# A metaformer layer on eight cores: W_proj's extra columns made on GpSimd, and a reordered fill

### What is the reference?

```python
# per core: one image, 1024 tokens of 384 channels; 12 heads of 32
qkv = layernorm(x) @ W_qkv
attn = softmax(q @ k.T * scale)                       # per head, 1024 x 1024
gw = softmax((q @ gp.T) / softplus(t))                # per head, 1024 x 20
attn = attn * (gw @ gw.T)
attn = attn / (attn.sum(over queries) + 1e-8)
x = x + (attn @ v) @ W_proj
h = gelu(layernorm(x) @ kron(c_fc_1, c_fc_2).T)       # c_fc_1 1536 x 32, c_fc_2 1 x 12
x = x + h @ kron(c_proj_1, c_proj_2).T
```

### What was edited?

- The 32 extra columns of W_proj are no longer made by TensorE from a transposed copy of W_proj in step 13. GpSimd multiplies and adds them in seven instructions before step 0, with VectorE's sums for the centring. The transposed W_proj and the block form of c_fc_2 are not loaded; c_fc_2 and W_proj are loaded before the later heads' W_qkv.
- Two tiles of scores are direct instead of three. The first head's q is stacked in two halves, the first of them before k; the fourth head's stacking moves to step 13.
- The first half of the first logits is made, taken, exponentiated and summed before step 0, the other half in steps 0 to 3.
- The remainder of fc1, two GpSimd instructions before step 0, moves to steps 0 and 9. The side work of steps 3 to 13 is laid out anew, and the stacking of g comes before the load of the row sums.

```diff
-DIRECT = 3
+DIRECT = 2
...
 SIDE = [
-    ("v", 0, 0, over(0, 3)), ("g", 0, 0, (4,)), ("g", 0, 1, (5,)), ("q", 1, 0, over(6, 2)),
-    ("lse", 0, 0, (8,)), ("v", 0, 1, over(8, 3)), ("q", 1, 1, over(11, 2)), ("m", 0, 0, (13,)), ("logit", 1, 0, (14,)), ("logit", 1, 1, (16,)),
+    ("v", 0, 0, over(0, 3)), ("g", 0, 0, (3,)), ("v", 0, 1, over(3, 2)), ("g", 0, 1, (5,)),
+    ("q", 1, 0, over(5, 3)), ("lse", 0, 0, (8,)), ("q", 1, 1, over(8, 5)), ("logit", 1, 0, (14,)), ("logit", 1, 1, (16,)),
...
-CENTRE_AT = 7
+W_PART_STEPS, FC1_AT = 7, 9
...
+        f2_sum, f2_mean = sb("f2_sum", [P, 1]), sb("f2_mean", [P, 1])
+        w_sum, w_mean = sb("w_sum", [P, KC]), sb("w_mean", [P, KC])
...
+        w_work = attn_flat[:, 0:3 * TOK]
+        w_blocks = w_work[:, 0:KC * DIM].rearrange("p (k j i) -> p k j i", k=KC, i=KIN)
+        w_rows = w_work[:, 0:KC * DIM].rearrange("p (a i) -> p a i", i=KIN)
+        w_halves = w_work[:, KC * DIM:KC * DIM + 6 * KC * KRON].rearrange("p (a i) -> p a i", i=6)
+        w_thirds = w_work[:, KC * DIM + 6 * KC * KRON:KC * DIM + 9 * KC * KRON].rearrange("p (a i) -> p a i", i=3)
+        w_pair = w_work[:, KC * DIM + 9 * KC * KRON:KC * DIM + 10 * KC * KRON]
...
+        def stacked_by(hd):
+
+            g, h = divmod(hd, HG)
+            return 6 * 16 * (g + 1) - (3 * 16 if h == 0 else 0)
...
             sp.dma_start(fc1_raw, fc1).then_inc(fc1_in, 16)
+            sp.dma_start(f2_s[:, :], fc2).then_inc(wproj_in, 16)
+            sp.dma_start(wproj[:, :, 0:DIM], w_proj).then_inc(wproj_in, 16)
             sp.dma_start(wqkv[:, 1:GROUPS, :, :, :], w_qkv[:, 1:GROUPS, :, :, :]).then_inc(qkv_in, 16)
-            for dst, src in ((f2_s[:, :], fc2), (f2_blocks[:, :, :], fc2_blocks), (w_proj_t_raw, w_proj_t),
-                             (wproj[:, :, 0:DIM], w_proj), (w_last[:, 0:DIM], w_proj_last), (p1_s[:, :, :], p1),
+            for dst, src in ((w_last[:, 0:DIM], w_proj_last), (p1_s[:, :, :], p1),
                              (p2_s[:, :], p2_blocks)):
                 sp.dma_start(dst, src).then_inc(weights_in, 16)
...
-                wait_taken(sp, "m", 0, 0)
+                sp.wait_ge(wide_ok, 1)
...
-            sp.wait_ge(qk0_hi, qk0_count("k", 1))
-            stack_k(0, (0, 2))
-            sp.wait_ge(qk0_lo, qk0_count("k", 1))
-            stack_k(0, (1,))
-            sp.wait_ge(qk0_hi, qk0_count("q", 1))
-            stack_q(0, (0, 1))
-            sp.wait_ge(qk0_lo, qk0_count("q", 1))
-            stack_q(0, (2,))
-            for hd in range(1, HG):
+            def stack_first_q(half, signal):
+
+                cols = slice(half * CH, (half + 1) * CH)
+                sp.wait_ge(qk0_hi, qk0_count("q", half))
+                for r, part in enumerate((q_hi, q_hi, q_lo)):
+                    if part is q_lo:
+                        sp.wait_ge(qk0_lo, qk0_count("q", half))
+                    sp.dma_start(q_st[HEAD_DIM * r:HEAD_DIM * (r + 1), 0, cols].bitcast(F32),
+                                 part[rows_of(0), cols].bitcast(F32)).then_inc(signal, 16)
+
+            def stack_both(hd):
                 stack_q(hd)
                 stack_k(hd)
+
+            stack_first_q(0, first_in)
+            sp.wait_ge(qk0_hi, qk0_count("k", 1))
+            stack((k_hi, k_lo, k_hi), k_st, rows_of(0), 0, first_in, (0, 2))
+            sp.wait_ge(qk0_lo, qk0_count("k", 1))
+            stack((k_hi, k_lo, k_hi), k_st, rows_of(0), 0, first_in, (1,))
+            stack_first_q(1, stacked[0])
+            for hd in (1, 2):
+                stack_both(hd)
...
-                jobs.append((max(split_step("g", g, PIECES - 1) + 1.5,
+                jobs.append((max(split_step("g", g, PIECES - 1) + (1.5 if g > 0 else 1.1),
...
-            jobs.append((side_done("m", 0, 0) + 1.3, load_last, 0))
+            jobs.append((LAG + 0.4, load_last, 0))
+            jobs.append((LAG + 0.2, stack_both, HG - 1))
...
-            rest_of_fc1(1)
-            rest_of_fc1(3)
-            pool.wait_ge(fc1_ok, 3)
...
+            def w_part(n):
+
+                if n == 0:
+                    pool.wait_ge(wproj_in, 16 * 2)
+                    pool.wait_ge(xt_mm, TT)
+                    pool.tensor_tensor(w_blocks, wproj[:, :, 0:DIM].rearrange("p k (j i) -> p k j i", i=KIN),
+                                       f2_s[:, :].unsqueeze(1).unsqueeze(1).broadcast_to([P, KC, KRON, KIN]),
+                                       ALU.mult).then_inc(w_part_step, 1)
+                    return
+                pool.wait_ge(w_part_step, n)
+                m = wproj[:, :, DIM:WIDE]
+                if n == 1:
+                    pool.tensor_tensor(w_halves, w_rows[:, :, 0:6], w_rows[:, :, 6:12], ALU.add).then_inc(w_part_step, 1)
+                elif n == 2:
+                    pool.tensor_tensor(w_thirds, w_halves[:, :, 0:3], w_halves[:, :, 3:6], ALU.add).then_inc(w_part_step, 1)
+                elif n == 3:
+                    pool.tensor_tensor(w_pair, w_thirds[:, :, 0], w_thirds[:, :, 1], ALU.add).then_inc(w_part_step, 1)
+                elif n == 4:
+                    pool.tensor_tensor(m, w_pair.rearrange("p (k j) -> p k j", k=KC),
+                                       w_thirds[:, :, 2].rearrange("p (k j) -> p k j", k=KC), ALU.add).then_inc(w_part_step, 1)
+                elif n == 5:
+                    pool.wait_ge(centred_ok, 3)
+                    pool.tensor_tensor(w_mean[:, :], w_sum[:, :], f2_mean[:, :].broadcast_to([P, KC]),
+                                       ALU.mult).then_inc(w_part_step, 1)
+                else:
+                    pool.tensor_tensor(m, m, w_mean[:, :].unsqueeze(2).broadcast_to([P, KC, KRON]),
+                                       ALU.subtract).then_inc(wide_ok, 1)
+
+            def weigh_g(g, these):
+
+                n = these.stop - these.start
+                pool.tensor_tensor(gw[:, these, 0:GP_NUM], gw[:, these, 0:GP_NUM],
+                                   grec[:, these].unsqueeze(2).broadcast_to([P, n, GP_NUM]), ALU.mult).then_inc(g_ok, 1)
...
+            for n in range(W_PART_STEPS):
+                w_part(n)
...
+                if s == 0:
+                    pool.wait_ge(g_rec, 1)
+                    weigh_g(0, slice(0, NT // 2))
+                    pool.wait_ge(g_ok, 1)
+                    rest_of_fc1(1)
+                    pool.wait_ge(fc1_ok, 2)
+                if s == FC1_AT:
+                    pool.wait_ge(g_split, 1)
+                    rest_of_fc1(3)
+                    pool.wait_ge(fc1_ok, 3)
                 if s in GW_NORM:
                     g = GW_NORM.index(s)
-                    pool.wait_ge(g_rec, g + 1)
-                    pool.tensor_tensor(gw[:, :, 0:GP_NUM], gw[:, :, 0:GP_NUM],
-                                       grec[:, :].unsqueeze(2).broadcast_to([P, NT, GP_NUM]), ALU.mult).then_inc(g_ok, 1)
+                    pool.wait_ge(g_rec, g + 2)
+                    weigh_g(g, slice(NT // 2 if g == 0 else 0, NT))
...
-            take_qk0("k", 1)
-            take_qk0("q", 1)
-            take_q0_whole(1)
             act.wait_ge(t_dve, 1)
             act.activation(tpar[:, 2:3], tpar[:, 1:2], ACT.Exp).then_inc(t_exp, 1)
             act.wait_ge(t_exp, 1)
             act.activation(tpar[:, 3:4], tpar[:, 2:3], ACT.Ln, bias=1.0).then_inc(t_act, 1)
+            take_qk0("k", 1)
+
+            def exp_g(these):
+                act.activation(gw[:, these, 0:GP_NUM], gw[:, these, 0:GP_NUM], ACT.Exp, scale=tpar[:, 6:7]).then_inc(g_exp, 1)
+
+            act.wait_ge(logit0_ok, 1)
+            act.wait_ge(t_dve, 4)
+            exp_g(slice(0, NT // 2))
+            take_qk0("q", 1)
+            take_q0_whole(1)
...
-                elif what == "m":
-                    act.copy(wproj[:, :, DIM:WIDE],
-                             side_ps[:, 0:KC * KRON].rearrange("p (k j) -> p k j", j=KRON)).then_inc(done, 1)
...
+                    act.wait_ge(wide_ok, 1)
+                    act.wait_ge(xt_mm, TT)
+                if j == 3:
+
                     act.wait_ge(fc1_ok, 3)
-                    act.wait_ge(xt_mm, TT)
...
             direct_scores(0, 0)
             qk0("q", 4)
-            direct_scores(0, 1).then_inc(s_mm, 1)
+            direct_scores(1, 0)
+            pe.wait_ge(gp_in, 16)
+            pe.wait_ge(qk0_lo, qk0_count("k", 1))
+            logits(0, 0, LOGIT_BANKS[0]).then_inc(logit0_mm, 1)
             qk0("q", 6)
-            for s in (1, 2):
-                direct_scores(s, 0)
+            for s in range(DIRECT):
                 direct_scores(s, 1).then_inc(s_mm, 1)
-            pe.wait_ge(gp_in, 16)
-            for part in range(NC):
-
-                pe.wait_ge(q0_whole, part + 1)
-                pe.wait_ge(qk0_lo, len(QK0) - 1 + part)
-                logits(0, part, LOGIT_BANKS[part]).then_inc(logit0_mm, 1)
...
-                        pe.wait_ge(g_ok, g + 1)
+                        pe.wait_ge(g_ok, g + 1 if g == 0 else g + 2)
+                    elif g == 0:
+                        pe.wait_ge(g_ok, 2)
...
```

(108 more changed lines are left out.)

### What did one profiled run look like?

The page is one execution under the profiler, slowest core; times in us unless marked ns, Lnnn a source line. Parts: engine busy times, 40 slices in busy tenths (PEclk is TensorE's granted clock), DMA queues, the critical chain, the costliest instruction groups (busy, mean ns, idle before and its releaser), DMA issues.

```text
span 339.3 us, 6269 instructions; the slowest of 8 cores (334.8 to 339.3 us)
## 1 busy us (share of the span) xinstructions
PE 322.5 (95%) x2062; PEld 212.7 (63%) x2062; DVE 268.6 (79%) x510; ACT 255.5 (75%) x396; POOL 164.6 (49%) x376
## 2 busy tenths in 40 slices
PE   7998989999999999999999989999999999999895
PEld 6877878656666566666665655756656655544662
DVE  3527785998899999889889889899999986655732
ACT  2325598778889989888887879899999985641782
POOL 4481170454673675347566446745543445452300
PEclk9997699999999999999999999999999999997999
DMA  7799708014008344530420734047040030000022
GB/s 195 176 298 251 175 11 180 4 31 109 18 9 180 72 100 97 120 85 1 96 60 1 170 79 99 15 112 177 11 93 18 16 94 4 15 2 12 1 86 102
DMA packets 14290, 28.62 MB, mean 84 GB/s; under 512 B 4370, under 2 KB 9138, under 8 KB 14130
## 3 DMA queue, kind: packets, MB, share of 16 engines
q1 hardware_dynamic: 13250, 26.92, 32.8%
q10 hardware_dynamic: 1008, 1.30, 1.4%
HBM read 6.08 MB, written 1.57 MB: 23 GB/s over the span
## 4 chain that ended last, share of the span: by engine, by line
PE 70%; DVE 11%; issue 6%; ACT 5%; DMA 4%; SPq 2%; POOL 1%; DVEq 0%; ACTq 0%; POOLq 0%
PE ps L968 12%; PE ps L930 11%; PE ps L949 11%; PE ps L996 11%; DVE neg_s L1201 5%; PE ps L869 5%; DVE attn L1220 4%; PE ps L877 4%; PE ps L786 3%; ACT neg_s L709 2%; PE ps L1060 2%; DMA q_st<-q_lo 2%; PE ps L1072 2%; PE ps L1086 2%; PE ps L1030 2%
## 5 line engine op out<-in xcount | busy, mean ns | idle before, releaser
L1220 DVE CUSTOM_DVE_ANT_0 attn<-ps,attn 128x1024 f32<-128x1024 f32 x96 | 117.1, 1220 | 28.3 <-PE ps L968 26.1
L709 ACT ACTIVATE neg_s<-neg_s,neg_max 128x1024 f32<-128x1024 f32 x96 | 110.5, 1152 | 27.8 <-DVE neg_s L1201 25.4
L1201 DVE TENSOR_SCALAR_CACHE_REDUCE neg_s<-ps 128x1024 f32<-128x1024 f32 x96 | 116.4, 1215 | 4.3 <-PE ps L930 4.3
L698 ACT ACTIVATE attn<-ps 128x1024 f32<-128x1024 f32 x96 | 97.5, 1016 | 9.5 <-PE ps L949 9.0
L564 POOL TENSOR_TENSOR crec<-csum,minus_one 128x1 f32<-128x1 f32 x96 | 52.8, 550 | 83.4 <-DVE csum L1220 83.2
L968 PE MATMUL ps<-gb_st,ga_st 96*128 96x512 f32 x192 | 70.6, 449 | 0.8 <-DVE csum L1220 0.6
L930 PE MATMUL ps<-k_st,q_st 96*128 96x512 f32 x186 | 64.7, 430 | 4.7 <-DVE neg_s L1201 3.5
L949 PE MATMUL ps<-q_st,k_st 98*128 98x512 f32 x192 | 63.0, 409 | 1.8 <-DVE csum L1220 1.5
L996 PE MATMUL ps<-attn,vc 128*32 128x256 f32 x768 | 51.8, 385 | 0.4 <-POOL vc L573 0.4
L930 PEld LDWEIGHTS ps<-k_st,q_st 96*128 96x128 f32 x186 | 31.3, 193 | 24.6 <-DVE neg_s L1201 19.8
L949 PEld LDWEIGHTS ps<-q_st,k_st 98*128 98x128 f32 x192 | 33.8, 189 | 17.7 <-ACT attn L698 8.7
(11 more groups left out here) (116 smaller groups left out, 339.0 us busy)
## 6 DMA issues: line engine op xcount, KB each, us to landing
k_st<-k_hi SPq DMA_DIRECT2D x24, 128.0 KB, 2.4
q_st<-q_hi SPq DMA_DIRECT2D x24, 128.0 KB, 2.3
ga_st<-g_hi SPq DMA_DIRECT2D x24, 128.0 KB, 2.3
gb_st<-g_hi SPq DMA_DIRECT2D x24, 128.0 KB, 2.4
k_st<-k_lo SPq DMA_DIRECT2D x12, 128.0 KB, 2.5
q_st<-q_lo SPq DMA_DIRECT2D x12, 128.0 KB, 2.5
ga_st<-g_lo SPq DMA_DIRECT2D x12, 128.0 KB, 2.3
gb_st<-g_lo SPq DMA_DIRECT2D x12, 128.0 KB, 2.3
```

What stands on the lines that cost most here:

```text
L698: act.activation(attn[:, j % RING, :], wide(st_bank(j)), ACT.Exp).then_inc(st_exp, 1)
L709: act.activation(neg_s[:, s % COPIES, :], neg_s[:, s % COPIES, :], ACT.Exp, bias=neg_max[:, s:s + 1], scale=-1.0, accum_out=row_sum[:, s:s ...
L1201: dve.tensor_scalar(neg_s[:, s % COPIES, :], wide(s_bank(s)), -1.0, 3.4e38, ALU.mult, ALU.min, accum_out=neg_max[:, s:s + 1]).then_inc(s_m ...
L1220: dve.tensor_tensor_reduce(a, wide(gg_bank(j)), a, 1.0, 1e-8, ALU.mult, ALU.add, csum[:, j:j + 1]).then_inc(a_ok, 1)
```

### What were the times without the change?

| what | us |
|---|---|
| time before, median of 3 (lowest to highest) | 339.83 (338.52 to 340.01) |
| the profiled execution's own time | 341.07 |
| its span, slowest of 8 cores (others from 334.8) | 339.3 |
| TensorE matmuls busy in the span | 322.5 (95%) |
| VectorE busy | 268.6 (79%) |
| ScalarE busy | 255.5 (75%) |
| GpSimd busy | 164.6 (49%) |
| TensorE busy from 100 to 180 | 80.0 of 80 |

### What was expected?

TensorE was taken to bound the steady part, so savings in the fill survive: 1.9 + 0.7 + 1.1 + 1.0 - 0.7 = 4.0 us of 339.83, giving 335.8 us, 8 in 10 between 332.5 and 339.3.

### Faster or slower?

The kernel now needs 1.4% more time.

The changed kernel took 345.19 us, median of 5 runs (343.31 to 346.77), against 339.83 us: a ratio of 1.0136 with a 95% interval of 1.0091 to 1.0182. It is slower by more than a per cent.

The account below looks back on a forecast made before the run.

Parts of the forecast that it names:

- The step that failed: Steady part: TensorE bounds the kernel there, so a microsecond saved before it should survive to the end.
- The clock term: Fill: a denser start may keep some of the full clock on TensorE, counted as 1.0 us won.
- 1.9 us of columns: TensorE's chain of waits: W_proj's 18 extra-column matmuls go, replaced by GpSimd before step 0; 1.9 us won.
- 0.7 us of a direct tile: Fill, TensorE: one direct score tile fewer, about 1.4 us against 0.71 us for a stacked one; 0.7 us won.
- VectorE's first tile: Fill: VectorE's first score tile moves behind half the logits, their sums and q's last remainder, by at least 1.22 us; 0.7 charged.
- The 1.1 us for the wait ahead of the first stacked tile: Fill, TensorE: the wait for the last piece of q goes, with q copied earlier and transfers less loaded; 1.1 us won.
- The rival that was named: Fill: W_proj lands 4 us late, so scores, stacks and fill slip together, giving 342.4 us; slower overall given 0.09.

### Why was the prediction wrong?

The forecast was 335.8 us, 4.0 us faster; the kernel came out 1.36% slower, 345.19 us.

The main cause is a new wait of TensorE, 4.0 us long on every core, in the last steps of the fill: it had run out of side work and waited for the first head's row sums, whose copy SyncE issued behind six copies of g. The wait took back what the earlier start had won, and the lower clock after it cost about 3.9 us more, give or take 2. Three runs show this. With products that nobody reads put into the wait, as long as the wait itself, so that the clock stayed at 1.00 on six of eight cores, the time was that of the kernel before (ratio 1.0020). With the old layout of side work alone put back it was the same (1.0019). With the old layout and the old order of copies both put back, and the rest of the change kept, the kernel was 1.0% faster than before (0.9897, interval 0.9811 to 0.9984). Between that run and the changed kernel lie about 8 us, give or take 3: 3.4 us of them stand at the first group-weight product (54.4 against 50.9 us, median of the cores), the rest came behind it.

Point by point:

- *The step that failed* is the first one, that a microsecond saved ahead of the steady part survives to the end. It was argued from the steady part, where TensorE is always busy (80.0 of 80 us from 100 to 180). In the fill it isn't: the end of the fill is set by a chain through the exponentials of the first head's 8 tiles, their sums, and copies that one queue issues at about 0.6 us each. The first stacked tile came 3.8 us sooner, the row sums 0.3 us later. Half of v, 24 matmuls, now ran between the two; with the old layout put back, the row sums came 2.5 us sooner than in the changed kernel, or 1.2 us sooner where the order of the copies had been put back in both.
- *The order of the copies* was in the diff as one number, 1.5 to 1.1, and was given no price. The six copies took 3.7 us to issue, and g was ready no sooner than the row sums (GpSimd splits its last piece right behind them); the order alone, put into the kernel before, cost 1.29% (1.0046 to 1.0211). But putting it back alone did not help the changed kernel (344.27 us, ratio 1.0143): with nothing to do on TensorE, the wait only moved to the g copies, 2.0 to 2.8 us, and the clock fell all the same. The two parts of the loss go together: one leaves a hole, the other decides which copy TensorE waits for in it.
- *The clock term had the wrong sign.* It was counted as 1.0 us won. From 30 to 45 us the clock did hold on more cores, falling on four instead of seven, but it fell on all eight after the new wait, to 0.50 for about 3 to 17 us, worked out from the granted clock of each 5 us. Core 0 ended at 336.3 us, core 2 at 344.4 us; 3.2 us of that were there at the first group-weight product, and 4.9 us came after it, while core 2 stayed at 0.50 until 70 us and core 0 was back at 1.00 from 60. With eight cores the slowest one counts, so a cost that falls on some cores and not on others is paid all the same: the best core ended at 335 to 336 us in each of the changed kernel's five runs, the slowest at 341.5 to 345.0. The Trainium skill, page "TensorE: Matmul & The Clock Gate", section "HAM oscillation — how this bites in real kernels", tells of a TensorE that idles for a DMA, drops to half its clock and starts the next work slow; the trace agrees, with 4.04 us idle and then 0.50 from 55 to 70 us on core 2.
- *The other terms.* The work taken from TensorE went as counted (1.9 us of columns, 0.7 us of a direct tile; neither was timed alone), and VectorE's first tile moved back by 1.7 us, from 26.51 to 28.21 us on core 0, where 1.2 us or more had been expected and 0.7 charged. The 1.1 us for the wait ahead of the first stacked tile did not hold: it had been read on core 6, and only one other core of the kernel before had such a wait (0.8 us); in the changed kernel five cores had one, of 0.4 to 1.6 us, now for the last piece of k. With both losing parts undone the first group-weight product came 1.3 us sooner than before, and 1.9 us of columns behind it were gone; together that is 3.2 us, and the median core ended 3.1 us sooner (333.65 against 336.75 us over the runs compared). That is about three quarters of the 4.0 us.
- *The rival that was named*, W_proj landing 4 us late and holding up the scores, had no part: it was there at 20.4 us on core 0, and GpSimd's columns were done at 26.9 us, more than 25 us before SyncE first copied from them.

What stays open is why the low clock comes and lasts so differently. After 2.0 to 2.8 us of waiting in the changed kernel with the order put back it came on all eight cores and lasted longer on most of them than after 4.0 us. After 2.2 to 2.6 us in the kernel before with g copied first, three cores stayed at 1.00. And with unread products of 8.0 us in place of the wait, so that none was left ahead of the first transposed tile, it still came on three cores. So the 3.9 us are the price in this kernel, not of a wait as such. And of the change's parts that pay, none was timed alone.

### What carries over to other kernels?

Side work placed where TensorE would have waited cost nothing here, and the same work moved ahead lengthened the chain that the wait belongs to. Before repacking it, look up which wait each piece was covering. Copies issued by one queue are a list with a price per entry: what the next stage needs first, and what is ready first, has to be ahead, and both orders should be added up. The Trainium skill, page "DMA: Bandwidth & Descriptors", section "Rules for kernel authors", says that spreading DMAs over issuing engines saves issue time only; here issue time was part of the cost, 3.7 us for six copies of which each landed in about 2.3 us, but no run here tried a second queue.

### What was not expected of the hardware?

A wait of TensorE can cost more than its length: 4.0 us idle, and then a lower clock on all eight cores, worth about 3.9 us by the run in which unread products of the same length took its place. It need not: after waits of 2.2 to 2.6 us in the kernel before with g copied first, three of eight cores kept the full clock. And a full-precision product of 256 columns was recorded as two matmuls of 0.22 us each, so that 18 of them took 8.01 us where 4.1 had been counted.
